# Attention steps of a fused attention and mixture-of-experts block: unrolled, reordered, with the first expert's weights split inside them

### What is the reference?

```python
# x [4, 1024, 256], 16 heads of 16, 8 experts, top 2, capacity 1.2*T*K/E, F = 1024, all float32
mod = (silu(c) @ wmod).reshape(4, 6, 1, 256)
sa, ca, ga, sb, cb, gb = ...              # ga and gb kept at least 0.25 from zero
h = layernorm(x) * (1 + ca) + sa
# attention: q = h @ Wq.T; v = h @ Wv.T; state_t = lam * state_(t-1) + v_t   (a scan along the sequence)
#   y = layernorm(q * state) * ln_gamma + ln_beta; attn = (y * silu(h @ Wg.T)) @ Wo.T
x = x + ga * attn
h = layernorm(x) * (1 + cb) + sb
# experts: softmax(h @ Wg + bg), top 2, gates to sum 1; each expert takes its first `capacity` tokens:
#   gelu(buf @ W1 + b1) @ W2 + b2, gathered back by the gates
x = x + gb * ffn
```

### What was edited?

All loops over the steps are written out. TensorE now computes the queries directly behind the values, then turns yn (s - 1), xn (s + 1), computes logits (of s - 4, where it was s - 3), turns y, computes the gates, turns h2 (of s - 3, where it was s - 2) and ends with the outputs of s - 1. GpSimd computes x, y and h reciprocal deviations of a step in one chain of small instructions, where x and y had one and h another. The logits have a PSUM bank of their own or, for the last four groups, one each. The weights of the first expert are loaded behind groups 0 and 2, cut into high parts in steps 7 to 10 and into low parts in steps 8 to 15. After step 15 the last groups' work is in a new order, with matmuls on TensorE whose result nobody reads (`spin_attention`), and the last two groups' h2 rows are made on VectorE with two fused operations per tile. The gates of the first 24 tiles are computed and stored apart from those of the last 8. The scaling of Wo for the four batches goes to steps 0, 1, 2 and 5.

```diff
-    TA = TILES - 3 * TG
+    TA = TILES - 4 * TG
...
@@ GpSimd
-            def step(s, r):
-                g, q = s - 2, r
-                if has(g):
-                    rstd(pool, "h", q, slice(0, 1), 3 * g)
-                    if not (isinstance(g, int) and g == GROUPS - 1):
-                        h2_rows(pool, g, q)
-...
-                    rstd(pool, "xy", r, slice(0 if has(s + 2) else 1, 2 if has(s) else 1), 4 * (s + 2))
+            for s in range(-2, GROUPS):
+                if has(s - 3):
+                    h2_normed(s - 3)
+                    h2_scaled(s - 3)
+                    h2_shifted(s - 3)
+                if s - 1 in WO_STEP:
+                    scaled_wo_lo(WO_STEP.index(s - 1))
+                rstds(s)
+                if s in WO_STEP:
+                    scaled_wo(WO_STEP.index(s))
+...
+            h2_normed(LAST_H2 - 1)
+            h2_scaled(LAST_H2 - 1)
+            h2_shifted(LAST_H2 - 1)
+            rstds(GROUPS)
+            rstds(GROUPS + 1)
+...
+            for part in range(2):
+                gate_pairs(part)
@@ ScalarE
+            for s in range(GROUPS):
+                if has(s - 4):
+                    h2_turned(s - 4)
+                if 7 <= s < 9:
+                    first_w1_hi(s - 7)
+                if 9 <= s < 11:
+                    first_w2_hi(s - 9)
+                if has(s - 1):
+                    y_normed(s - 1)
+                if has(s + 1):
+                    x_normed(s + 1)
+                if has(s - 1):
+                    y_affine(s - 1)
+...
+                if has(s + 1):
+                    h_rows(s + 1)
+...
+                if has(s - 1):
+                    z_hi(s - 1)
+                if has(s + 1):
+                    h_hi(s + 1)
+                if s < GROUPS - 1:
+                    gate_of(s)
@@ TensorE
+            def spin_attention(n, b=BG):
+                for _ in range(n):
+                    pe.matmul(psum[:, b, :], whi[:, 0, 0, 0:P], whi[:, 0].rearrange("p k d -> p (k d)"), start=True,
+                              stop=True)
+...
+            for s in range(GROUPS):
+...
+                values(s)
+...
+                queries(s)
+                if has(s - 1):
+                    turn_yn(s - 1)
+                if has(s + 1):
+                    turn_xn(s + 1)
+                if has(s - 4):
+                    logits(s - 4)
+                turn_y(s)
+...
+                gates_of(s)
+                if has(s - 3):
+                    turn_h2(s - 3)
+...
+                if has(s - 1) and s < GROUPS - 1:
+                    outputs_of(s - 1)
+            pe.wait_ge(s_h32, KD * GROUPS)
+            spin_attention(8, BX)
+            turn_yn(GROUPS - 1)
+            outputs_of(GROUPS - 2)
+            logits(GROUPS - 4)
+            pe.wait_ge(s_gate, GROUPS)
+            spin_attention(2)
+            outputs_of(GROUPS - 1)
+            turn_h2(GROUPS - 3)
+            spin_attention(2)
+            logits(GROUPS - 3)
+            spin_attention(3)
+            turn_h2(GROUPS - 2)
+            spin_attention(2)
+            logits(GROUPS - 2)
+            turn_h2(GROUPS - 1)
+            spin_attention(2)
+            logits(GROUPS - 1)
@@ VectorE
+            for s in range(GROUPS - 1):
+                states(s)
+                y_product(s)
+...
+                    gated(s - 1)
+...
+                    logits_in(s - 4)
+                y_stats(s)
+                    z_lo(s - 1)
+                means("y", s)
+                    h_lo(s + 1)
+...
+                if 8 <= s < 12:
+                    first_w1_lo((s - 8) // 2, s % 2)
+                if 12 <= s:
+                    first_w2_lo(s - 12)
+                    residual(s - 1)
+                    x_stats(s + 3)
+                    h_stats(s - 1)
+                    means("x", s + 3)
+                    means("h", s - 1)
+...
+            select(GATE_PARTS[0], 0)
+            first_w2_lo(3)
+            gated(GROUPS - 1)
+            residual(GROUPS - 2)
+            z_lo(GROUPS - 1)
+            h_stats(GROUPS - 2)
+            means("h", GROUPS - 2)
+            last_centred(GROUPS - 2)
+            residual(GROUPS - 1)
+            h_stats(GROUPS - 1)
+            means("h", GROUPS - 1)
+            last_shifted(GROUPS - 2)
+            last_centred(GROUPS - 1)
+            last_shifted(GROUPS - 1)
```

More of the change, by code:

```diff
@@ L175, in adaln_block @@
         st = {n: two(f"st_{n}", [P, TG, 6]) for n in "xyh"}
[L177 to L185, removed]
+        mv, ve, nm, rs, nr = (two(f"{n}_", [P, 3, TG] + last) for n, last in (
+            ("mv", [2]), ("ve", []), ("nm", []), ("rs", []), ("nr", [])))
+        KIND = {"x": 0, "y": 1, "h": 2}
         xn = two("xn", [P, TG, D])
@@ L269, in adaln_block @@
         s_mv = {n: sem(f"meanvar_{n}") for n in "xyh"}
-        s_rs = {n: sem(f"rstd_{n}") for n in ("xy", "h")}
+        s_rs = sem("rstd")
+        s_h2a, s_h2v = sem("last_h2_part"), sem("last_h2")
         (s_xn, s_xT, s_h32, s_hhi, s_hlo, s_v, s_q, s_g, s_state, s_y, s_gate, s_yT, s_yn, s_ynT, s_z, s_zg, s_zghi,
@@ L346, in product @@
                 mm.then_inc(done, 1)
[L348 to L358, removed]
-        def has(g):
[L361 to L416, removed]
+        def has(g):
+            return 0 <= g < GROUPS
@@ L445, in _ @@
             sp.dma_start(MB[:, :, 0, :], mod_rows[:, 0, :].partition_broadcast(P)).then_inc(s_ga, 16)
+            for g in range(XFIRST, XFIRST + 2):
+                load_x(g, g % 2)
             sp.wait_ge(s_modrow, 4)
@@ L459, in _ @@
[L459 to L472, removed]
@@ new lines, in _ @@
+            store_x1(0)
+            for g in range(XFIRST + 2, GROUPS):
+                load_x(g, g % 2)
+            store_x1(1)
+            sp.wait_ge(s_mb, 32)
+            for g in range(GROUPS):
+                store_rows(g)
+                if has(g + 2):
+                    store_x1(g + 2)
+                if g == 3:
+                    sp.wait_ge(s_zeros, 1)
+                    sp.dma_start(out_t[:, TILES:, :], zeros[:].unsqueeze(1).broadcast_to([P, ET, D])).then_inc(s_zero, 16)
+                if g == 0:
+                    sp.dma_start(W1raw[:], w1[0].rearrange("(k p) f -> p k f", p=P)).then_inc(s_w1, 16)
+                if g == 2:
+                    sp.dma_start(W2raw[:], w2[0].rearrange("(k p) d -> p k d", p=P)).then_inc(s_w2, 16)
+                if g == 8:
+                    sp.dma_start(b2r[:], b2.partition_broadcast(P)).then_inc(s_b2, 16)
@@ L489, in _ @@
             load_weights(1)
-            sp.wait_ge(s_gates, 3)
-            sp.dma_start(rows_t[:, :, 2 * D:], gates[:]).then_inc(s_gateout, 16)
+            for part, ts in enumerate(GATE_PARTS):
+                sp.wait_ge(s_gates, 3 * part + 3)
+                sp.dma_start(rows_t[:, ts, 2 * D:], gates[:, ts, :]).then_inc(s_gateout, 16)
             for e in range(2, E):
@@ new lines, in rstds, with h2_normed @@
+                if scaled.stop > scaled.start:
+                    pool.wait_ge(s_rs, rstd_done(s, 3))
+                    pool.tensor_tensor(nr[r][:, scaled], nm[r][:, scaled], rs[r][:, scaled], ALU.mult).then_inc(s_rs, 1)
+            def h2_normed(g):
+                q = g % 2
+                pool.wait_ge(s_rs, rstd_done(g + HS))
+                for t in range(TG):
+                    pool.tensor_scalar(xn2[q][:, t, :], x1[q][:, t, :], nm[q][:, KIND["h"], t:t + 1],
+                                       rs[q][:, KIND["h"], t:t + 1], ALU.add, ALU.mult).then_inc(s_xn2, 1)
@@ new lines, in h2_scaled, with h2_shifted @@
+            def h2_scaled(g):
+                q = g % 2
+                if g == 0:
+                    pool.wait_ge(s_mb, 16 * 2)
+                pool.wait_ge(s_xn2, TG * g + TG)
+                for t in range(TG):
+                    pool.tensor_tensor(xn2[q][:, t, :], xn2[q][:, t, :], MB[:, g // GPB, 2, :], ALU.mult)\
+                        .then_inc(s_h2m, 1)
+            def h2_shifted(g):
+                q = g % 2
+                need(pool, s_h2T, g - 1)
+                need(pool, s_h2out[q], 16 * (g // 2))
+                pool.wait_ge(s_h2m, TG * g + TG)
+                for t in range(TG):
+                    pool.tensor_tensor(h2[q][:, t, :], xn2[q][:, t, :], MB[:, g // GPB, 1, :], ALU.add)\
+                        .then_inc(s_h2, 1)
@@ L730, in _, with x_normed, y_normed @@
-            sweep(act, step)
+            def x_normed(g):
+                q = g % 2
+                act.wait_ge(s_rs, rstd_done(g - XS))
+                need(act, s_xT, g - 1)
+                hold(act)
+                for t in range(TG):
+                    act.activation(xn[q][:, t, :], X[:, TG * g + t, :], ACT.Identity, bias=nr[q][:, KIND["x"], t:t + 1],
+                                   scale=rs[q][:, KIND["x"], t:t + 1]).then_inc(s_xn, 1)
+            def y_normed(g):
+                q = g % 2
+                act.wait_ge(s_rs, rstd_done(g))
+                need(act, s_ynT, g - 1)
```

(186 more changed lines are left out.)

446 lines of the change are left out of this document (173 added, 273 removed).

### What did one profiled run look like?

The page is one execution under the profiler, slowest core; times in us unless marked ns, Lnnn a source line. Parts: engine busy times, 40 slices in busy tenths (PEclk is TensorE's granted clock), DMA queues, the critical chain, the costliest instruction groups (busy, mean ns, idle before and its releaser), DMA issues.

```text
span 640.2 us, 12473 instructions
## 1 busy us (share of the span) xinstructions
PE 576.2 (90%) x4134; PEld 544.3 (85%) x4134; DVE 458.0 (72%) x1076; ACT 270.8 (42%) x484; POOL 362.6 (57%) x407
## 2 busy tenths in 40 slices
PE   4877898888966589999999999999999999999994
PEld 2677787888855489989999999999999999998994
DVE  2775777787778968778676769776769776776653
ACT  4354656665552265335234236234236233443210
POOL 6368877787881472654554575644575644452233
PEclk9998999999995799999999999999999999999997
DMA  7379222212123363553473484573484563352223
GB/s 261 117 206 363 78 74 74 98 49 98 67 83 107 93 182 100 119 154 64 86 193 82 76 223 92 105 187 83 77 222 91 106 185 82 67 84 26 26 25 35
DMA packets 54298, 72.67 MB, mean 114 GB/s; under 512 B 9048, under 2 KB 45788, under 8 KB 53984
## 3 DMA queue, kind: packets, MB, share of 16 engines
q0 software_dynamic: 17488, 31.16, 25.2%
q1 hardware_dynamic: 35920, 39.16, 18.8%
q10 hardware_dynamic: 832, 1.58, 0.7%
HBM read 47.84 MB, written 24.04 MB: 112 GB/s over the span
## 4 chain that ended last, share of the span: by engine, by line
PE 57%; DVE 5%; issue 2%; DMA 1%; ACT 0%; DVEq 0%; ACTq 0%; POOL 0%; POOLq 0%
PE psum L342 18%; PE psum L344 18%; PE psum L343 18%; PE psum L968 3%; DVE glo L1409 2%; DVE ghi L1407 1%; DVE W1lo L1392 1%; DMA xg<-token_rows,gidx 1%; DVE yu L1377 0%; ACT hThi L763 0%; DVE hTlo L1359 0%; DVE hTlo L1348 0%; PE psum L977 0%; DVE gs L1371 0%; DVE yb L1381 0%
## 5 line engine op out<-in xcount | busy, mean ns | idle before, releaser
L619 POOL DMA_INDIRECT out<-yb,sidx x77 | 122.1, 1586 | 173.9 <-DVE yb L1381 143.7
L772 ACT ACTIVATE g<-psum,b1c 128x512 f32<-128x512 f32 (+2 forms) x168 | 101.7, 612 | 126.3 <-PE psum L344 121.4
L342 PE MATMUL psum<-W2hi,ghi 128*128 128x256 f32 (+1 forms) x536 | 151.8, 283 | 0.8 <-DVE yu L1377 0.8
L344 PE MATMUL psum<-W2hi,glo 128*128 128x256 f32 (+1 forms) x536 | 151.5, 283 | 0.0
L343 PE MATMUL psum<-W2lo,ghi 128*128 128x256 f32 (+1 forms) x536 | 151.2, 282 | 0.0
L342 PE MATMUL psum<-hThi,W1hi 128*128 128x384 f32 (+3 forms) x344 | 120.2, 349 | 1.6 <-DVE hTlo L1348 1.4
L343 PE MATMUL psum<-hTlo,W1hi 128*128 128x384 f32 (+3 forms) x344 | 117.7, 342 | 0.0
L344 PE MATMUL psum<-hThi,W1lo 128*128 128x384 f32 (+3 forms) x344 | 117.7, 342 | 0.0
L604 POOL DMA_INDIRECT xg<-token_rows,gidx x80 | 90.9, 1137 | 32.4 <-issue 31.8
L1409 DVE TENSOR_TENSOR glo<-g,ghi 128x512 fp32r<-128x512 f32 (+2 forms) x168 | 100.7, 600 | 5.8
L342 PEld LDWEIGHTS psum<-W2hi,ghi 128*128 128x128 f32 (+1 forms) x536 | 101.1, 189 | 1.6 <-DVE yu L1377 1.4
(11 more groups left out here) (184 smaller groups left out, 998.1 us busy)
## 6 DMA issues: line engine op xcount, KB each, us to landing
W1raw<-w SPq DMA_DIRECT2D x8, 1024.0 KB, 5.5
W2raw<-w SPq DMA_DIRECT2D x8, 1024.0 KB, 5.8
X<-x SPq DMA_DIRECT2D x16, 256.0 KB, 2.9
token_rows<-GB SPq DMA_DIRECT2D x16, 256.0 KB, 2.7
out<-x SPq DMA_DIRECT2D x16, 256.0 KB, 2.2
token_rows<-h SPq DMA_DIRECT2D x16, 256.0 KB, 2.5
out<-zeros SPq DMA_DIRECT2D x1, 1280.0 KB, 7.2
xg<-token_rows,gidx POOLq DMA_INDIRECT x80, 3.8
```

What stands on the lines that cost most here:

```text
L342: eng.matmul(dst, lh, rh, start=(i == 0), stop=False)
L344: mm = eng.matmul(dst, ll, rh, start=False, stop=(i == n - 1))
L619: pool.indirect_dma_start(out=out, out_offset=bass.IndirectOffsetOnAxis(ap=sidx[:, e, t:t + 1].bitcast(U32), axis=0), in_=yb[:, t, :], in_ ...
L772: act.activation(g32[m % NG][:, 0:n], psum[:, m % 4, 0:n], ACT.Gelu_apprx_tanh, bias=b1c[:, e, m:m + 1]).then_inc(s_gelu, 1)
```

### How fast was the old version?

| | |
|---|---|
| time, median of 3 | 642.5 us (642.27 to 642.72) |
| profiled execution: time, span | 642.07 us, 640.2 us |
| PE busy | 576.2 us (90%) |
| VectorE busy | 458.0 us (72%) |
| GpSimd busy | 362.6 us (57%) |
| ScalarE busy | 270.8 us (42%) |
| mean granted TensorE clock | 0.962 |
| first indirect gather starts | 223.05 us |

### What was expected?

Attention steps were taken to be bound by latency, with TensorE busiest but not alone in setting the pace. The sum was 642.5 - 12 - 3 - 6 = 621.5 us; predicted 621 us, range 611 to 631 us.

### Faster or slower?

Run time went down by 4.3%.

The changed kernel takes 614.65 us (613.9 to 617.4, 4 runs) against 642.38 us before: ratio 0.9566, interval 0.9547 to 0.9585, 27.7 us less. The profiled execution took 613.9 us, its span is 612.1 us (before 640.2 us) and its mean granted clock 0.985 (before 0.962).

What follows compares the result with a forecast made beforehand.

Steps and rivals of the forecast that it cites:

- shorter steps: Attention stage: steps of 9.2 us in place of 10.0 us, 15 steps saving 12 us.
- the early steps: Early attention steps: waits for GpSimd's h2 rows (5.0 us) and a late mean (10.0 us), 3 us of that given back.
- behind the last step: After the last attention step: clock kept up, two VectorE operations for the last h2 rows, no weight split there, about 6 us earlier.
- latency: Attention steps: TensorE has about 8.8 us of work in 10.0 us and idles 1.2 us, waiting for yn and ysb.
- The step of 9.2 us: Attention steps: expected at 9.2 us, not the full 8.8, because three engines are then near 85%.
- the turn of yn behind the queries: TensorE in each attention step: yn turned behind both values and queries, 1.4 us more cover.
- a single chain of deviations: GpSimd in each attention step: one rstd chain, about 1.4 us of instructions.
- The other side: Attention steps: VectorE or GpSimd wait on each other, 10.6 us a step, about 646 us in all; chance of slower 0.05.
- Gates stored apart: After attention: storing the first gates apart brings nothing, as the first gather waits behind the table at 221.32 us.
- The experts' 409 us: Expert stage: its 409 us stay.
- the weight splits inside the steps: VectorE in the last eight attention steps: the splits add about 0.6 us a step.

### Why the prediction came true in its total, and where its terms were off

The forecast was 621 us with a range of 611 to 631; measured were 614.65 us. Its sum had 12 us from shorter steps, 3 us from the early steps and 6 us behind the last step. Measured in the profiles were 23.6 us from all fifteen steps and 4.5 us from the rest. So the steps were under-estimated by 8.6 us and the end over-estimated by 1.5; the range of 10 us to either side took in the difference.

**What set the steps: latency, as forecast.** The forecast said that TensorE has 8.8 us of work in a step of 10.0 us and that the loss is latency. That holds: after the change a later step (5 to 15) takes 8.74 us, and TensorE is busy 31.12 of 32 us where it was 28.09. Before, it waited 8.6 us in nine steps for yn (the normalised q*state rows) and 3.0 us for ysb (q*state); after, both waits are gone.

**The step of 9.2 us: mis-sized.** The forecast stopped short of TensorE's own work because three engines would be near 85% busy. By its own figures they are not at 85% in a step of 9.2 us: TensorE comes to 8.8 of 9.2 (96%), VectorE to 7.8 plus 0.6 (91%), GpSimd to 7.95 less 1.4 (71%). VectorE did go to 29.67 of 32 us, and TensorE still reached its bound; the high share cost nothing here. The later ten steps gave 100.1 - 87.4 = 12.7 us, not 8.

**The early steps: mis-sized.** The five steps from 0 to 5 gave 10.9 us, where 7 were expected (3 us for them alone and their 4 us of the 12). Before, GpSimd also scaled the output weights Wo for one batch in each of steps 0 to 3. Its timeline before, steps 2 and 3:

```profile
51.33 1.42 POOL L550 TENSOR_TENSOR wos<-wraw,MB 128x256 f32<-128x256 f32 x2
53.52 1.29 POOL L553 TENSOR_TENSOR wolo<-wos,wohi 128x512 fp32r<-128x512 f32 x1 [0.77 <-ACT wohi L728]
54.90 0.55 POOL L389 TENSOR_SCALAR ve_h<-mv_h 128x2 f32<-128x2 f32 x1
...
63.72 1.42 POOL L550 TENSOR_TENSOR wos<-wraw,MB 128x256 f32<-128x256 f32 x2
```

From 51.33 to 63.72 us GpSimd goes through one step without waiting for any mean: 12.4 us, of which 54.90 - 51.33 = 3.6 are Wo. That is the step's length there (12.6 and 12.7 us), and a table of TensorE's waits does not show it. The change spreads this work (steps 0, 1, 2 and 5) and shortens the rest; steps 2, 3 and 4 now take 9.0 to 9.7 us, and steps 0 and 1 together 19.5 instead of 21.6. TensorE's granted clock also went from 0.91 to 1.00 from step 0 to 5. What that gave by itself is not shown; in steps 2 and 3 GpSimd's own work was the limit before, so it can be little there. The spreading alone is not enough: with GpSimd's old order of the h2 rows put back and the Wo steps left spread, steps 0 to 5 took 56.5 us.

**Which part did it.** The forecast named the turn of yn behind the queries first, and a single chain of deviations as 1.4 us less work. To the place of the h2 rows on GpSimd (the rows of the second layernorm) it gave no price in the later steps. The runs rank them otherwise. Put back in the changed kernel, GpSimd's order (h2 rows of group s - 2 ahead of y's deviations, h in a chain of its own) gives 642.1 us: all of the gain is lost. Only the chain of its own gives 622.1 us, yn turned before the queries gives 623.1 us, and writing out the loop alone gives the kernel before 3.6 us (638.8 us). By the lengths of the fifteen steps the three put back cost 22.6, 4.9 and 8.5 us. So the place of the h2 rows weighs most. Its size is not that of the waits alone: with GpSimd's order back, TensorE's granted clock is 0.91 in steps 0 to 5 and 0.93 in steps 5 to 15, against 1.00 in both after the change. By an estimate from these figures that is at most some 12 of the 27.5 us, and 2.7 us more lie before step 0. The new place is needed in the changed kernel and is not sufficient: moved alone in the written-out kernel before, it gives 644.6 us, and with the order of the queries, of two VectorE products, of y's statistics and of ScalarE's xn (the normalised x rows) changed as well, 649.6 us.

**The main cause, then:** steps 5 to 15 went from 10.0 to 8.74 us and steps 0 to 5 from 11.7 to 9.5 us in the mean, 23.6 of 28.1 us, because the new order as a whole leaves no loop of waits over TensorE, VectorE, GpSimd and ScalarE that is longer than TensorE's own work in a later step: it is busy 31.12 of 32 us. Its largest single piece is that the h2 rows, some 5 us of GpSimd, no longer stand between the mean of h and the deviations of y. With them back, the mean of y is ready at 124.2 us and its deviations start at 125.87; without them they start 0.3 us after the mean. What the smallest sufficient set of moves is stays open. In the written-out kernel before with all those moves made, which took 649.6 us, TensorE waited 0.7 us a step for the logits to leave the bank that xn's turn uses, and the outputs waited for the low part of the gated product, which VectorE made behind the statistics of x and y. The change gives the logits a bank of their own and moves the statistics of x to the end of the step, but neither was tried apart.

**The other side.** A cyclic wait in every step, at 10.6 us, was named as the way to a slower kernel. The changed kernel has none, but kernels with a part of its moves have: 10.1 to 10.7 us a step and 644.6 to 649.6 us.

**Behind the last step: 6 us expected, about 4 measured.** From the product of step 15 to the last logits it was 25.1 us and is 21.3. The matmuls that fill TensorE there, whose result nobody reads, hold the clock up only in part: without them it is 23.2 us and the kernel takes 617.9 us. With them, products from about 167.6 us on still run at half clock (0.21 us apart instead of 0.12, granted 0.51 from 167.5 to 171 us), behind a wait of TensorE of 1.42 us for the low part of the gated product. The Trainium skill, page "TensorE: Matmul & The Clock Gate", Part 1, says that the clock is gated down by default and released by activity; the trace agrees, with 0.89 granted from 160 to 176 us and 0.82 there without the filling matmuls.

**Gates stored apart: nothing, as forecast.** The last gates are done at 184.98 us; the table of the first gather starts at 193.44 and the gather at 194.66 us. **The experts' 409 us: as forecast,** 409.5 against 409.4. What the weight splits inside the steps bring or cost was not tried by itself; they took VectorE 0.68 us each, one to a step, where 0.6 us were expected, and with them VectorE is at 29.67 of 32 us while TensorE's work still sets the step.

### What carries over to other kernels?

In a software pipeline over several engines, look for loops: follow a step's product round until it comes back to its own engine, count over how many steps it runs, and divide the time by them; work of another stage that an in-order engine does inside such a loop counts in full, even where that engine idles elsewhere. The pattern of the step lengths does not tell the loop: steps that took 9.2 and 11.6 us by turns had a granted clock of 1.00 and 0.85 by turns, and equal steps of 10.7 us came with the h2 rows still ahead of y's deviations. Follow the waits, and look at the granted clock of each step before a lost microsecond is put down to the order. One move taken out of a new order can lose the whole gain, and the same move alone can bring none, so test moves in both directions, and look at every engine for gaps, not only at the busiest.

### What did the runs show of the hardware?

**VectorE and GpSimd slow each other.** The gated product zg (two SBUF inputs) took 0.70 us in the median before and takes 1.10 us after. It runs beside GpSimd's h2 rows in both. Before, it started 0.3 to 0.65 us behind the first of their three operations, and GpSimd paid the most: that operation took 0.79 us a tile in the mean, against 0.56 after the change. Now zg starts in most steps 0.09 to 0.43 us behind the third operation, and both pay: that operation took 0.73 us a tile at its shortest and 1.19 at its longest. The later zg starts behind it, the shorter it is (1.17 us when 0.10 us behind, 0.84 us when 0.43 us behind), and its start behind that operation and its length add up to 1.27 or 1.28 us in all eight of these cases, as if zg waited for the same moment, the end of the first tile. The Trainium skill, page "SBUF — State Buffer", section "SBUF: two separate sides", says that a VectorE operation with two SBUF inputs and a GpSimd operation that reads SBUF share a port pair, which the one that starts first holds for its whole instruction while the other waits; these times agree.

**GpSimd's small powers go by elements.** The power of 128x2 took 0.71 us, of 128x4 1.04 and of 128x6 1.35 us; one of 128x32 took 5.46 us, of 128x24 4.20 us. The small sizes lie on a line of about 0.16 us for each element of a partition and 0.4 us besides (an estimate from these times), so joining two chains saves the 0.4 us once and two small instructions.

**The first products can run at half speed.** In the profile of the kernel with h's chain apart the first values' matmuls start 0.21 us apart, in that of the changed kernel 0.12 us, on the same work; the product of step 0 then starts at 23.3 instead of 20.9 us. The granted clock is given as 1.00 in both. Two or three microseconds between single runs can come from there; the lengths of the steps do not contain them.
